# The order of the output projection's stage in a transformer block with routed experts, residual sums moved from GpSimd to VectorE, and weight loads ahead of the table read

## What was changed

TensorE now transposes block b-1 after head 7 of block b (range 0 to 6), computes its logits after head 9 and its counts after head 14, so that all of b-1 is done within the projection of b. VectorE normalises block b, adds the bias to the residual of block b+1, chooses and places b. The counts' operands (mask, lower, ones) are bf16. GpSimd only scatters. ScalarE and VectorE split the first experts' weights before the copy of x1T and before the choice of experts. SyncE loads the weights of experts 2 and 3 behind the last block's stores, before it waits for the scatters, and then reads the table.

```diff
--- before.py
+++ after.py
@@ -906,7 +906,7 @@
         ot = [sb(f"ot{k}", [P, H, 2, P], F32R, kb=1 + 16 * k) for k in range(2)]
         wo_s = [sb(f"wo{s}", [P, H, C], F32R) for s in "hl"]
         wo_last = sb("wo_last", [P, H - WO_EARLY, C])
-        lower, ones = sb("lower", [P, P]), sb("ones", [P, P])
+        lower, lower_b, ones = sb("lower", [P, P]), sb("lower_b", [P, P], BF16), sb("ones", [P, P], BF16)
         bo_b = sb("bo_b", [P, C])
         rwT = sb("rwT", [P, NC, E])
         eps = sb("eps", [P, 1])
@@ -924,7 +924,7 @@
         top, topi, topf = sb("top", [P, TOPK]), sb("topi", [P, TOPK], U32), sb("topf", [P, TOPK])
         ntop, et, esum, einv = sb("ntop", [P, 1]), sb("et", [P, TOPK]), sb("esum", [P, 1]), sb("einv", [P, 1])
         hot = sb("hot", [P, TOPK, E])
-        mask = sb("mask", [P, E])
+        mask = sb("mask", [P, E], BF16)
         count = sb("count", [P, E])
         posn = sb("posn", [P, E])
         pick = sb("pick", [P, TOPK, E])
@@ -952,7 +952,7 @@
         turned, copied, routed, topped, exped = sem("turned"), sem("copied"), sem("routed"), sem("topped"), sem("exped")
         masked, summed, placed = sem("masked"), sem("summed"), sem("placed")
         scattered = [sem(f"scattered{k}") for k in range(2)]
-        iota_ready, tok_next = sem("iota_ready"), sem("tok_next")
+        iota_ready, lower_ready = sem("iota_ready"), sem("lower_ready")
 
         def wo_part(n):
 
@@ -965,7 +965,7 @@
                              .rearrange("o p j g h t -> (o p) (j g) h t")).then_inc(ot_in[k][s], 16)
             sp.dma_start(xr[k][:], x[bass.ds(b * P, P), :]).then_inc(xr_in[k], 16)
 
-        def sync(sp, load_weights):
+        def sync(sp, load_weights, load_next):
             load_block(sp, 0, 0)
             sp.dma_start(wo_last[:], wo[:, WO_EARLY:, :]).then_inc(wo_last_in, 16)
             sp.dma_start(bo_b[:], bo.partition_broadcast(P)).then_inc(const_in, 16)
@@ -1001,6 +1001,7 @@
             with sp.Fori(3, NB // 2 - 1) as i:
                 step(i)
             step(NB // 2 - 1, last=True)
+            load_next(sp)
             sp.wait_ge(spare_out, (3 * CH + NB) * 16)
             for k in range(2):
                 sp.wait_ge(x1_out[k], 16 * (NB // 2))
@@ -1009,6 +1010,7 @@
 
         def tensor(pe):
             PART = H // PARTS
+            TURN, ROUTE, SUM = 7, 9, 14
 
             def project(b, k, heads, first):
 
@@ -1027,6 +1029,7 @@
                 if early:
                     pe.wait_ge(const_in, 64)
                     pe.wait_ge(ones_ready, 1)
+                    pe.wait_ge(lower_ready, 1)
                 if not early:
                     pe.wait_ge(copied, b)
                 for c in range(NC):
@@ -1044,7 +1047,7 @@
             def sums(b):
 
                 pe.wait_ge(masked, b + 1)
-                nc.tensor.matmul(cum[:], lower[:], mask[:], start=True, stop=True)
+                nc.tensor.matmul(cum[:], lower_b[:], mask[:], start=True, stop=True)
                 nc.tensor.matmul(tot[:], ones[:], mask[:], start=True, stop=True).then_inc(summed, 1)
 
             def step(i, first):
@@ -1054,19 +1057,21 @@
                     pe.wait_ge(ot_in[k][0], i * 16 + 16)
                     if not first:
                         pe.wait_ge(normed, b - 1)
-                    project(b, k, range(H // 2), first and k == 0)
-                    if not first:
-                        sums(b - 2)
-                    if not (first and k == 0):
+                    after = not (first and k == 0)
+                    project(b, k, range(TURN), not after)
+                    if after:
                         turn(b - 1, 1 - k, first)
+                    project(b, k, range(TURN, H // 2), not after)
                     pe.wait_ge(ot_in[k][1], i * 16 + 16)
-                    project(b, k, range(H // 2, 3 * H // 4), first and k == 0)
-                    if not (first and k == 0):
+                    project(b, k, range(H // 2, ROUTE), not after)
+                    if after:
                         logits(b - 1, first)
-                    project(b, k, range(3 * H // 4, H), first and k == 0)
+                    project(b, k, range(ROUTE, SUM), not after)
+                    if after:
+                        sums(b - 1)
+                    project(b, k, range(SUM, H), not after)
 
             loop(pe, NB // 2, step)
-            sums(NB - 2)
             turn(NB - 1, 1, False)
             logits(NB - 1, False)
             sums(NB - 1)
@@ -1084,14 +1089,14 @@
                     b = i * 2 + k
                     act.wait_ge(var_ready, b + 1)
                     nc.scalar.activation(sd[:], mv[:, 1:2], ACT.Sqrt, bias=eps[:]).then_inc(sd_ready, 1)
+                    if last:
+                        weights_hi(act, b)
                     act.wait_ge(turned, b + 1)
                     if not (first and k == 0):
                         act.wait_ge(routed, b)
                     nc.scalar.copy(x1T[:], xtp[:]).then_inc(copied, 1)
                     act.wait_ge(topped, b + 1)
                     nc.scalar.activation(et[:], top[:], ACT.Exp, bias=ntop[:], accum_out=esum[:]).then_inc(exped, 1)
-                    if last:
-                        weights_hi(act, i * 2 + k)
 
             step(0, True)
             with act.Fori(1, NB // 2 - 2) as i:
@@ -1109,7 +1114,9 @@
                 dve.wait_ge(wo_hi, n + 1)
                 nc.vector.tensor_tensor(wo_s[LO][:, part, :], wo_part(n), wo_s[HI][:, part, :].bitcast(F32),
                                         ALU.subtract).then_inc(wo_lo, 1)
-            dve.wait_ge(iota_ready, 1)
+            dve.wait_ge(iota_ready, 3)
+            dve.wait_ge(const_in, 64)
+            nc.vector.tensor_copy(lower_b[:], lower[:]).then_inc(lower_ready, 1)
 
             def chain(done, links, b):
 
@@ -1138,6 +1145,11 @@
                 nc.vector.tensor_scalar(x1[k][:], h[k][:], mv[:, 0:1], rstd[:], ALU.subtract, ALU.mult
                                         ).then_inc(normed, 1)
 
+            def residual(b, k, n):
+
+                dve.wait_ge(xr_in[k], n * 16 + 16)
+                nc.vector.tensor_tensor(xb[k][:], xr[k][:], bo_b[:], ALU.add).then_inc(biased, 1)
+
             def choose(b):
 
                 link = chain(choose_step, 6, b)
@@ -1148,7 +1160,9 @@
                 link(nc.vector.tensor_copy(topf[:], topi[:]))
                 link(nc.vector.tensor_tensor(hot[:], iota_e[:].unsqueeze(1).to_broadcast([P, TOPK, E]),
                                              topf[:].unsqueeze(2).to_broadcast([P, TOPK, E]), ALU.is_equal))
-                nc.vector.tensor_reduce(mask[:], hot[:].rearrange("p k e -> p e k"), AX_X, ALU.add).then_inc(masked, 1)
+                with nc.allow_low_precision(reason="each sum is zero or one"):
+                    nc.vector.tensor_reduce(mask[:], hot[:].rearrange("p k e -> p e k"), AX_X, ALU.add
+                                            ).then_inc(masked, 1)
                 dve.wait_ge(exped, b + 1)
                 link(nc.vector.reciprocal(einv[:], esum[:]))
                 link(nc.vector.tensor_scalar(wk[:], et[:], einv[:], None, ALU.mult))
@@ -1165,72 +1179,46 @@
                 link(nc.vector.scalar_tensor_tensor(slot[:], topf[:], float(CAP), pos[:], ALU.mult, ALU.add))
                 if not early:
                     dve.wait_ge(scattered[k], i * (16 * TOPK))
+                    nc.vector.tensor_scalar(pair[k][:, :, 0], pair[k][:, :, 0], float(2 * P), None, ALU.add)
                 nc.vector.tensor_copy(pair[k][:, :, 1], wk[:])
                 nc.vector.tensor_tensor(slot_i[k][:], slot[:], over[:], ALU.add).then_inc(placed, 1)
 
-            def step(i, first, second=False, last=False):
+            def step(i, first, last=False, end=False):
                 for k in range(2):
                     b = i * 2 + k
                     normalise(b, k, i, first)
-                    if k == 1:
-                        place(b - 1, 0, i, first)
-                    elif not first:
-                        place(b - 1, 1, i - 1, second)
-                    choose(b)
+                    if not (end and k == 1):
+                        residual(b + 1, 1 - k, i + k)
                     if last:
                         weights_lo(dve, b)
-
+                    choose(b)
+                    place(b, k, i, first)
+
+            residual(0, 0, 0)
             step(0, True)
-            step(1, False, second=True)
-            with dve.Fori(2, NB // 2 - 2) as i:
+            with dve.Fori(1, NB // 2 - 2) as i:
                 step(i, False)
-            for i in (NB // 2 - 2, NB // 2 - 1):
-                step(i, False, last=True)
-            place(NB - 1, 1, NB // 2 - 1, False)
+            step(NB // 2 - 2, False, last=True)
+            step(NB // 2 - 1, False, last=True, end=True)
 
         def gpsimd(pool):
-            nc.gpsimd.iota(iota_e[:], [[1, E]], base=0, channel_multiplier=0, allow_small_or_imprecise_dtypes=True)
```

(65 more changed lines are left out.)

## The program it belongs to

```python
# x: (1, 2048, 512); Wo: (2048, 512)
x = layernorm(x + attention(x) @ Wo + bo)        # attention: 16 heads of 128
logits = x @ router_weight.T                     # 64 experts
topw, topi = top_k(softmax(logits), 8)
topw = topw / sum(topw)
pos = running count of earlier (token, choice) pairs with the same expert
xe[expert, pos] = x                              # capacity 256, later pairs are dropped
ye = (silu(xe @ gate) * (xe @ up)) @ down        # gate_up (64, 512, 384), down (64, 192, 512)
y = sum over the 8 choices of topw * ye[expert, pos]
out = layernorm(x + y)
```

## Baseline

| | us |
|---|---|
| time, median of three runs (2185.49 to 2188.23) | 2186.07 |
| the profiled execution's own time | 2206.82 |
| its span in the trace | 2204.9 |
| busy in the span: TensorE, weight loads | 2043.2, 1813.5 |
| busy in the span: VectorE, ScalarE, GpSimd | 1622.9, 1361.7, 873.6 |
| first projection matmul of the stage begins at | 1381.1 |
| last one begins at | 1608.2 |
| 768 projection matmuls, median of one as the trace shows it | 0.389 |

### Profiler output for the unedited kernel

One profiled execution on the slowest core, in us unless ns is written; L12 is line 12 of the kernel. 1 busy time (PEld: TensorE's weight loads), 2 busy tenths in 40 slices (PEclk: granted clock), 3 DMA queues, 4 the chain that ended last, 5 costly groups with the idle time before them and its releaser, 6 DMA issues. The chain is left out here.

```text
span 2204.9 us, 40680 instructions
## 1 busy us (share of the span) xinstructions
PE 2043.2 (93%) x13314; PEld 1813.5 (82%) x13314; DVE 1622.9 (74%) x3103; ACT 1361.7 (62%) x2735; POOL 873.6 (40%) x821
## 2 busy tenths in 40 slices
PE   8999989999999999999999998989928999999990
PEld 6888878988889888898888987777728999999980
DVE  5899987877778767777677775545536888888874
ACT  3677766766667656766566664322316778778771
POOL 1000023323233323333233332266665777777760
PEclk9999999999999999999999999999969999999995
DMA  7558563010620115201252000886526999999987
GB/s 247 186 209 286 213 232 103 25 63 22 195 83 29 58 52 181 73 25 59 98 176 73 25 21 29 313 268 213 192 84 192 298 297 295 296 295 301 295 218 246
DMA packets 141958, 361.78 MB, mean 164 GB/s; under 512 B 17744, under 2 KB 35024, under 8 KB 137168
## 3 DMA queue, kind: packets, MB, share of 16 engines
q1 hardware_dynamic: 109008, 292.21, 38.1%
q0 software_dynamic: 32768, 67.26, 12.7%
HBM read 223.49 MB, written 136.05 MB: 163 GB/s over the span
## 5 line engine op out<-in xcount | busy, mean ns | idle before, releaser
L651 PE MATMUL p_S<-p_kT,p_q 128*128 128x512 f32 (+3 forms) x1920 | 473.6, 377 | 12.3 <-ACT p_prob L727 10.2
L651 PEld LDWEIGHTS p_S<-p_kT,p_q 128*128 128x128 f32 x1920 | 324.0, 190 | 61.2 <-ACT p_prob L727 15.8
L838 POOL TENSOR_SCALAR p_prob<-p_prob,p_inv 128x128 f32<-128x128 f32 (+7 forms) x256 | 191.2, 747 | 457.4 <-DVE p_inv L787 457.4
L838 POOL TENSOR_SCALAR p_prob<-p_prob,p_inv,p_part 128x1024 f32<-128x1024 f32 x128 | 153.0, 1195 | 495.5 <-DVE p_inv L792 495.5
L663 PE MATMUL p_TP<-p_ident,p_prob 128*128 128x128 f32 x2176 | 303.6, 274 | 1.8 <-DVE p_pT1l L798 1.8
L1591 POOL DMA_INDIRECT sum_scratch<-p_y,p_tokT x128 | 235.8, 1842 | 84.5 <-ACT p_y L1458 64.6
L776 DVE TENSOR_REDUCE p_nmax<-p_S 128x1 f32<-128x1024 f32 (+7 forms) x256 | 251.9, 984 | 23.1 <-PE p_S L651 22.0
L663 PEld LDWEIGHTS p_TP<-p_ident,p_prob 128*128 128x128 f32 x2176 | 245.4, 141 | 26.0 <-DVE p_pT1l L798 5.6
L736 ACT CAST p_pT1h<-p_TP 128x512 fp32r<-128x512 f32 (+3 forms) x320 | 154.8, 526 | 152.8 <-PE p_TP L663 152.6
L736 ACT CAST p_pT0h<-p_TP 128x512 fp32r<-128x512 f32 (+3 forms) x320 | 155.1, 527 | 149.6 <-PE p_TP L663 148.4
L684 PE MATMUL p_O<-p_pT0h,p_v 128*128 128x256 f32 x1088 | 227.5, 293 | 6.0 <-DVE p_pT0l L798 6.0
(11 more groups left out here) (214 smaller groups left out, 4535.9 us busy)
## 6 DMA issues: line engine op xcount, KB each, us to landing
p_w_raw<-in_gu SPq DMA_DIRECT2D x64, 768.0 KB
qk_scratch<-p_qout SPq DMA_DIRECT2D x80, 512.0 KB, 2.8
p_q<-qk_scratch SPq DMA_DIRECT2D x16, 2048.0 KB, 9.3
o_scratch<-p_oT SPq DMA_DIRECT2D x128, 256.0 KB, 2.3
p_ot<-o_scratch SPq DMA_DIRECT2D x32, 1024.0 KB
p_w_raw<-in_gu SPq DMA_DIRECT2D x64, 256.0 KB
v_scratch<-p_vout SPq DMA_DIRECT2D x16, 512.0 KB, 3.2
p_t_raw<-in_dn SPq DMA_DIRECT2D x32, 256.0 KB
```

The source lines that it names most:

```text
L651: mm = nc.tensor.matmul(out, x, y, start=(n == 0), stop=(n == 2))
L838: nc.gpsimd.tensor_scalar(prob[k][:, cols], prob[k][:, cols], inv[:, k:k + 1], scale, ALU.mult, ALU.mult).then_inc(normed, 1)
```

## A guess before measuring

TensorE's projections were taken as the work from 1381 to 1654.6 us, stalled by late x1T copies. Savings of 13 + 6 + 4 = 23 us of 2186 gave 2163 us, range 2148 to 2182.

## Measured

The kernel needs nearly the same time, 0.27% less.

The kernel after takes 2180.81 us (median of nine runs, 2178.29 to 2182.16) against 2187.54 us for the kernel before (nine runs, 2185.29 to 2188.80): a ratio of 0.9973, 95% interval 0.9964 to 0.9981, or 6.7 us less. The profiled execution of the kernel after took 2180.41 us, as its timed runs do; that of the kernel before took 2206.82, some 19 us more than its own. So the spans of the two traces differ by 26.3 us where the kernels differ by 6.7.

A forecast was written before the change was run, and what follows sets the result against it.

The forecast's parts named there:

- 13 us within the projections of the output stage: Output projections: eleven blocks without the stall save about 16 us, less 2 for unstalled blocks and 1 for casts; net 13.
- 6 at the table read: Stage's end: with GpSimd's backlog gone and normalising not behind the casts, the read comes about 6 us sooner after the last projection.
- 4 at the first gathers: TensorE's 7.97 us wait for gathered rows that travel with 2.3 MB of weights: earlier weight loads save 4 us.
- The supposed cause of the stall: Output projections: late x1T copies coupled to GpSimd's residual addition behind its eight scatters; stalled blocks take 14.9 us, others 12.8.
- The term of 0.6 us a block for placing: Placing within its own block runs about 2 us into the next, delaying normalising; 0.6 us a block allowed, so 13.4.
- The deduction of 1 us for the weight casts ahead of the copy: Output projections: weight casts placed ahead of the x1T copy cost another 1 us.
- The way to the other side that the prediction named: Scatters, not the addition, hold x1T copies 5 us late in eleven or more blocks: about 2225 us; slower given 0.12.

## Looking back

### Why the gain was 7 us and not 23

The prediction summed three gains: 13 us within the projections of the output stage, 6 at the table read and 4 at the first gathers. The last two came; the first was a loss of 6 us. The kernel before was profiled a second time, without an edit. Against that profile, the change makes the projections 6.0 us longer (203.6 to 209.6), brings the table read 7.8 us nearer to the last projection (35.5 to 27.7) and the gathered rows another 3.5 us nearer (10.7 to 7.2): 5.3 us in sum. Ahead of and behind these parts the trace of the kernel after is 1.7 us longer, and the second profile of before is the fastest of its eight runs, 2.6 us under their median; the timed runs say 6.7 us.

What the 6.7 us come from was tried in parts. The kernel before with the bias addition moved to VectorE alone took 2185.08 us, a ratio of 0.9993 (0.9984 to 1.0002); with the weight loads ahead of the table read alone 2186.97 us, 1.0002 (0.9993 to 1.0011); with both together 2181.34 us, 0.9972 (0.9961 to 0.9982), as much as the whole change. So the gain is there once these two are together, and neither alone has one that can be told from zero.

**The main cause: the 13 us were read from a stall that the timed runs don't have.** The prediction took eleven blocks of 14.9 us, in which ScalarE's copy of x1T (the transposed block) waited some 6 us for an event that the profile can't assign, and set them against blocks of 13.4 us. Those blocks stood in one profiled execution, which took 2206.82 us where the timed runs took 2186. When the same kernel was profiled once more, it took 2184.20 us, its projections took 203.6 us and not 227.1, and no copy waited for an unassigned event. These 23.5 us are the gap between the two executions, 22.6 us, to within 1 us. Both numbers stood side by side from the start, and the text under the table of the kernel before even says that the profile is some 20 us longer and isn't to be compared with the median. The step that failed was to take the 13 us from that trace and subtract them from the median. A stall whose cost is as large as the gap between the profiled execution and the timed ones has to be charged to that gap first. The measured 2180.8 us still lies within the stated range of 2148 to 2182; that is owed to the width of the range and not to the mechanism, whose largest term had the wrong sign.

**The supposed cause of the stall stays open.** The prediction tied the late copies to GpSimd's residual addition, because they ended when it ended. With that addition alone moved to VectorE the kernel took 2185.08 us and not 15 us less; and with the addition still on GpSimd two further profiles show blocks of 12.67 us without a stall. So the addition does not bring the stall by itself, and moving it saved the timed runs nothing that can be told from zero. Whether it had a part in the stall of the one execution no run shows, as the stall was seen in none since; what the unassigned event was isn't settled either.

**The term of 0.6 us a block for placing was right in kind and against the wrong base.** The prediction said that placing within the same block would run into the next and delay normalising until the transposes want it, for a period of 13.4 us. The period is 13.2. But the base is 12.75 and not 14.9, so this term, counted as a small deduction, is what the stage really changes by. The deduction of 1 us for the weight casts ahead of the copy isn't seen: the last four blocks, in which the casts stand, take 52.7 us after the change and 53.9 in the second profile of before. The timeline of the kernel after shows the circle, from one block's transposes to the next:

```profile
1518.56 0.66 PE L1036 MATMUL p_xtp<-p_ident,p_x 128*128 128x128 f32 x4 [0.47 <-DVE p_x L1145]
...
1520.45 1.00 PE L1044 MATMUL p_lg<-p_rwT,p_x1T 128*128 128x64 f32 x8
...
1521.60 0.23 DVE L1157 MAX8 p_top<-p_lg 128x8 f32<-128x64 f32 x1 [2.50 <-PE p_lg L1044]
...
1524.79 0.20 PE L1050 MATMUL p_cum<-p_mask,p_lower_b 128*128 128x64 bf16 x1
...
1525.34 0.23 DVE L1174 TENSOR_TENSOR p_posn<-p_cum,p_count 128x64 f32<-128x64 f32 x1
...
1528.06 0.16 DVE L1184 TENSOR_TENSOR p_slot_i<-p_slot,p_over 128x8 uint32<-128x8 f32 x1
...
1528.55 0.69 DVE L1137 TENSOR_TENSOR p_h<-p_acc,p_xb 128x512 f32<-128x512 f32 x1 [0.33 <-issue]
...
1531.25 0.55 DVE L1145 TENSOR_SCALAR p_x<-p_h,p_mv,p_rstd 128x512 f32<-128x512 f32 x1 [0.31 <-DVE p_rstd L1141]
```

Transposes at 1518.56, logits at 1520.45, the choice from 1521.60, sums (the expert counts) at 1524.79, placing from 1525.34 to 1528.06, the next normalising from 1528.55 until x1 is there at 1531.80, and the next transposes at 1531.85: 13.3 us, each step close behind the one that it needs. TensorE waits 0.5 us at the transposes. With placing put behind the next block's normalising the blocks took 12.49 us and these waits were gone, so it is placing that closes the circle. The timed runs of that kernel spread from 2177.1 to 2187.1 us with a median of 2180.6, which can't be told from the 2180.8 of the kernel after. Its profiled execution, the slowest of the five, waited 6 us for attention rows and read the table 3 us later behind the last projection; the four others weren't profiled.

**The gain of 6 us at the table read was right: it measured 7.8.** GpSimd's eight scatters of a block take some 10 us. In the kernel before they are still those of the block before when the last slots are placed, and GpSimd goes from one batch to the next with a pause of 0.9 us. With placing in the block's own projection, GpSimd waits 1.7 us for the last slots. Counted from the start of the last projection, the last slots are placed 3.0 us sooner (15.6 us and not 18.6), and their first scatter follows after 1.0 us and not 5.7. It is the other side of the circle: what makes the table earlier makes each block longer. A kernel with all of the change but the new order took 2181.34 us, ratio 0.9972 (0.9961 to 0.9982), against 0.9973 for the whole change; so the order, with the bf16 counts and the other small edits that came with it, gives 7.5 us at the end and takes 6.3 in the blocks, and is worth nothing that these runs can tell from zero.

**The 4 us at the gathers were right for the whole change, and not for its part alone.** Putting the weight loads back behind the table read cost 3.6 us (2184.44 us). The same loads moved ahead in the kernel before gained nothing (2186.97 us, ratio 1.0002): the gathers were 3.5 us nearer, but GpSimd stood 6.1 us between two scatters while the loads ran, where the kernel before shows a pause of 2.2, and the table read came 4.9 us later. With the additions on VectorE too, the pause was 2.2 us again and the gain was there. Why the pause grows in the one and not in the other wasn't tried. The profiles give one lead: a queue of kind instruction moves a packet 2.7 to 3.2 us into the long pause, with the loads under way, and 0.2 to 0.7 us into the pause of the kernel before; in the kernel with both moves it does so by 1594.5, ahead of the loads, which are issued from 1595.3 on, and of the pause. Whose instructions these are the profiles don't say.

**The way to the other side that the prediction named did not occur.** It had the copies of x1T wait for the scatters in eleven or more blocks, for 2225 us (its terms, eleven times 5 us less 10, come to 2231). In the kernel after the copies follow the transposes at once, with scatters under way.

### What to carry to other kernels

Before a term of the sum is read from a trace, set the profiled execution's own time beside the timed median; where they differ by as much as the stall is worth, the stall is a property of that execution until a second profile shows it again. When work is moved to an earlier place so that it ends sooner at the end of a loop, follow the circle of dependences from one iteration to the next: if the moved step now lies on it, the loop pays its lateness in every iteration, and the end gets it back once. What early loads are worth has to be measured in the kernel in which they will stand: the same loads beside the same scatters gained nothing in one kernel and 3.6 us in the other.

### What the runs showed of the hardware

A kernel can have one execution with a stall that none of its later runs has: eleven waits of some 6 us each, all ended by an event that the profile doesn't assign, in an execution of 2206.8 us among runs of 2184 to 2189.

GpSimd's addition holds up even small operations of VectorE. In the second profile of the kernel before (timeline), placing's last operation on 8 elements a partition takes 0.16 us as a rule, and 1.96 us where GpSimd's addition begins beside it; it ends at 1543.81, with the addition at 1543.77.

```profile
1541.85 1.96 DVE L1169 TENSOR_TENSOR p_slot_i<-p_slot,p_over 128x8 uint32<-128x8 f32 x1
1542.45 1.32 POOL L1202 TENSOR_TENSOR p_xb<-p_xr,p_bo_b 128x512 f32<-128x512 f32 x1
```

The Trainium skill, page "SBUF — State Buffer", section "SBUF: two separate sides", says that the pair of ports shared by these two engines is an exclusive lock held for the whole instruction, which a VectorE operation with two inputs in SBUF needs against a GpSimd operation that reads SBUF. By that rule this operation waits for the addition's end, and the trace agrees on the end, to 0.04 us. On the start it doesn't: VectorE's operation is recorded as starting 0.60 us ahead of the addition, and would by its usual 0.16 us have been over before it. One block later the copy ahead of this operation took 1.75 us in place of 0.17 and also ended 0.04 us behind the addition. The held operations cost the kernel before nothing that shows: its blocks are 12.67 us with the additions on GpSimd and 12.67 without.
